# A CIN recommender tower in float32: part of the layer 2 sums of the last two chunks on GpSimd, and layer 3 placed later among the last quads

### What does this kernel compute?

```python
e = stack([tbl_f[ids[:, f]] for f in range(64)], axis=1)         # (512, 64, 16)
x = e
for W, b in ((W0, b0), (W1, b1), (W2, b2)):                      # W: (128, 64*64), (128, 128*64), (128, 128*64)
    z = einsum('bhd,bfd->bhfd', x, e).reshape(B, h * f, d)
    x = einsum('oc,bcd->bod', W, z) + b[None, :, None]
    outs.append(x.sum(axis=2))                                   # (512, 128) of each layer
h = concatenate(outs + [dense_ctx], axis=1)                      # (512, 400)
h = maximum(h @ W_top1 + b_top1, 0)
h = maximum(h @ W_top2 + b_top2, 0)
y = h @ W_top3                                                   # (512, 1)
```

### What was edited?

In chunks 6 and 7 five quads each are scaled by ScalarE out of PSUM into a ring of four SBUF buffers (in the buffers of `prod`, no longer in use by then). GpSimd adds them up in `sums_pool` and adds that to `sums_act` at the start of its fold. The bank of such a quad is free once ScalarE has scaled it. In chunk 7 quad 13 goes from ScalarE to VectorE's own form, so VectorE has quads 0, 3, 6, 9 and 12 to 15 of it, and adds quads 1, 4 and 11. Layer 3 of the first 32 samples, four pieces of 16 fields, stood ahead of quads 5, 7, 9 and 11 of chunk 7; now three stand ahead of quads 9, 13 and 15, and the fourth behind quad 15. Its copy out of PSUM moves behind the last gram's copies, and the MLP's first product moves to another bank.

```diff
-ACT_QUADS_AT = {0: [6, 7, 9, 10, 12, 13, 15], NCHUNKS - 1: [1, 2, 4, 5, 7, 8, 10, 11, 13]}
+ACT_QUADS_AT = {0: [6, 7, 9, 10, 12, 13, 15], NCHUNKS - 1: [1, 2, 4, 5, 7, 8, 10, 11]}
+POOL_QUADS_AT = {NCHUNKS - 2: [2, 5, 8, 11, 14], NCHUNKS - 1: [2, 5, 7, 8, 10]}
+SCALED_RING = 4
...
-L3_AMONG = {5: (0, 4), 7: (4, 8), 9: (8, 12), 11: (12, 16)}
+L3_AMONG = {9: (0, 4), 13: (4, 8), 15: (8, 12)}
...
+        quads_scaled = prod[:, 0:2, :].rearrange("p r (n m) -> p (r n) m", m=BANK)
+        sums_pool = prod[:, 2, 0:BANK]
...
-        hid1_ps = l1_ps[:, P:P + KH1 * BATCH]
+        hid1_ps = z_ps[:, 4, 0:KH1 * BATCH]
...
 (GpSimd)
+            def add_scaled(n):
+                at = POOL_QUADS.index(n)
+                if n == POOL_QUADS[0] or chunk_of(POOL_QUADS[at - 1]) < chunk_of(n):
+                    return
+                pool.wait_ge(scaled_out, at + 1)
+                first = pool_adds(n) == 1 or chunk_of(POOL_QUADS[at - 2]) < chunk_of(n)
+                if pool_adds(n) > 1:
+                    pool.wait_ge(pool_added, pool_adds(n) - 1)
+                nc.gpsimd.tensor_tensor(sums_pool, quads_scaled[:, at % SCALED_RING, :], quads_scaled[:, (at - 1) % SCALED_RING, :] if first else sums_pool,
+                                        ALU.add).then_inc(pool_added, 1)
...
             def fold(k):
                 total = sums_act[:, k % 2, :]
                 pool.wait_ge(scaled_added, act_quads((k + 1) * QUADS))
+                if k in POOL_QUADS_AT:
+                    pool.wait_ge(pool_added, pool_adds(POOL_QUADS[pool_quads((k + 1) * QUADS) - 1]))
+                    nc.gpsimd.tensor_tensor(total, total, sums_pool, ALU.add).then_inc(pool_joined, 1)
+                    pool.wait_ge(pool_joined, list(POOL_QUADS_AT).index(k) + 1)
...
 (VectorE)
-                if n >= ADD_BEHIND and by_act(n - ADD_BEHIND):
+                if n >= ADD_BEHIND and by_both(n - ADD_BEHIND):
                     add_quad(n - ADD_BEHIND)
...
 (ScalarE)
+            def scale_out(n):
+                at = POOL_QUADS.index(n)
+                act.wait_ge(quad_done, n + 1)
+                if at >= SCALED_RING:
+                    act.wait_ge(pool_added, pool_adds(POOL_QUADS[at - SCALED_RING]))
+                for f in range(QUAD):
+                    made = nc.scalar.mul(quads_scaled[:, at % SCALED_RING, f * MAPS:(f + 1) * MAPS], quad_bank(n)[:, f * MAPS:(f + 1) * MAPS], scale_of(n, f))
+                made.then_inc(scaled_out, 1)
...
-                if by_act(n):
+                if by_pool(n):
+                    scale_out(n)
+                elif by_act(n):
                     scale_quad(n)
-                if n == NQUADS - QUADS + max(L3_AMONG) + 1:
-                    store_part3(0)
...
+            store_part3(0)
             store_part3(1)
...
 (TensorE)
+            def bank_free(n):
+                if by_pool(n):
+                    pe.wait_ge(scaled_out, pool_quads(n + 1))
+                elif by_act(n):
+                    pe.wait_ge(scaled_added, act_quads(n + 1))
+                else:
+                    pe.wait_ge(dve_summed, dve_terms(n + 1))
...
             k = NCHUNKS - 1
-            pe.wait_ge(part3_ready, 1)
+            layer3(0, max(end for _, end in L3_AMONG.values()), L3_STEPS)
+            bank_free(NQUADS - 4)
             pe.wait_ge(mlp_in, 16 * 5)
             pe.wait_ge(sum1_done, NBLOCKS)
             hidden1(0)
             hidden1(3)
             make_gram(k, (0, 1, 2, 3))
```

More of the change, by code:

```diff
@@ L107, in by_act, with by_pool, by_both, pool_quads @@
     return n % QUADS in ACT_QUADS_AT.get(chunk_of(n), ACT_QUADS)
+def by_pool(n):
+    return n % QUADS in POOL_QUADS_AT.get(chunk_of(n), [])
+def by_both(n):
+    return by_act(n) and not by_pool(n)
 def act_quads(end):
-    return sum(by_act(n) for n in range(end))
+    return sum(by_both(n) for n in range(end))
+def pool_quads(end):
+    return sum(by_pool(n) for n in range(end))
+POOL_QUADS = [n for n in range(NQUADS) if by_pool(n)]
+def pool_adds(n):
+    done = [pool_quads((k + 1) * QUADS) - pool_quads(k * QUADS) - 1 for k in POOL_QUADS_AT if k < chunk_of(n)]
+    return sum(done) + max(1, pool_quads(n) - pool_quads(chunk_of(n) * QUADS))
 def dve_terms(end):
-    return QUAD * (end - act_quads(end))
+    return QUAD * (end - act_quads(end) - pool_quads(end))
 SET = 32
@@ L218, in dlrm_tower @@
         scaled_ready, scaled_added, act_folded = sem("scaled_ready"), sem("scaled_added"), sem("act_folded")
-        prod_by_pool = sem("prod_by_pool")
+        prod_by_pool, scaled_out, pool_added, pool_joined = sem("prod_by_pool"), sem("scaled_out"), sem("pool_added"), sem("pool_joined")
         chunk_summed, x2_ready = sem("chunk_summed"), sem("x2_ready")
@@ L350, in _ @@
                     product(POOL_PRODUCT_AT[n])
+                if by_pool(n):
+                    add_scaled(n)
             fold(NCHUNKS - 1)
@@ L535, in _ @@
             for n in range(NQUADS - ADD_BEHIND, NQUADS):
-                if by_act(n):
+                if by_both(n):
                     add_quad(n)
@@ L648, in quad @@
                 if n >= Z_BANKS:
[L649 to L652, removed]
+                    bank_free(n - Z_BANKS)
                 if n < WHOLE_QUADS:
```

### What did one profiled run look like?

One profiled execution on the slowest core, in us unless ns is written; L12 is line 12 of the kernel. 1 busy time (PEld: TensorE's weight loads), 2 busy tenths in 40 slices (PEclk: granted clock), 3 DMA queues, 4 the chain that ended last, 5 costly groups with the idle time before them and its releaser, 6 DMA issues.

```text
span 191.1 us, 3246 instructions; the slowest of 8 cores (185.3 to 191.1 us)
## 1 busy us (share of the span) xinstructions
PE 173.1 (91%) x1028; PEld 130.5 (68%) x1028; DVE 136.7 (72%) x353; ACT 108.1 (57%) x355; POOL 90.9 (48%) x100
## 2 busy tenths in 40 slices
PE   0999986999999897999898999999998999997985
PEld 0999964333678675778675787787666667676974
DVE  0125529999999978856798896889899999468000
ACT  2301374945455488658485965956697896471021
POOL 3754752978968994598652895015004013002000
PEclk9999999999999999999999999999999999999695
DMA  5994477470018349910159800000000000000000
GB/s 85 305 311 125 153 226 246 126 210 7 9 56 218 85 171 315 345 57 7 29 105 231 273 8 0 2 0 0 5 0 0 0 0 5 0 3 0 0 3 2
DMA packets 6449, 17.78 MB, mean 93 GB/s; under 512 B 1166, under 2 KB 3215, under 8 KB 5152
## 3 DMA queue, kind: packets, MB, share of 16 engines
q1 hardware_dynamic: 5408, 17.32, 30.4%
q0 software_dynamic: 1024, 0.26, 1.8%
HBM read 17.18 MB, written 0.39 MB: 92 GB/s over the span
## 4 chain that ended last, share of the span: by engine, by line
PE 55%; DVE 27%; issue 7%; ACT 5%; POOL 3%; DMA 2%; DVEq 0%; SPq 0%; ACTq 0%; POOLq 0%
DVE sums_dve L494 11%; PE l_ps L641 10%; PE z_ps L667 10%; PE z_ps L671 8%; PE z_ps L668 8%; PE g_ps L747 6%; DVE sums_act L508 6%; DVE prod L464 4%; ACT z_ps L582 3%; PE z_ps L703 3%; DVE prod L468 3%; PE g_ps L694 2%; PE z_ps L742 2%; PE l_ps L703 2%; DMA consts<-in_consts 2%
## 5 line engine op out<-in xcount | busy, mean ns | idle before, releaser
L582 ACT ACTIVATE z_ps<-z_ps,x0t 128x128 f32<-128x128 f32 x304 | 82.3, 366 | 44.1 <-PE z_ps L671 36.3
L494 DVE SCALAR_TENSOR_TENSOR sums_dve<-z_ps,x0t,sums_dve 128x128 f32<-128x128 f32 x192 | 53.8, 342 | 9.8 <-PE z_ps L671 8.2
L667 PE MATMUL z_ps<-w_high,x_high 128*128 128x512 f32 x112 | 49.7, 443 | 4.1 <-DVE sums_act L508 3.4
L508 DVE TENSOR_TENSOR sums_act<-z_ps,sums_act 128x512 f32<-128x512 f32 x68 | 46.5, 684 | 8.2 <-ACT z_ps L582 6.8
L671 PE MATMUL z_ps<-w_high,x_low 128*128 128x512 f32 x112 | 44.0, 393 | 0.0
L668 PE MATMUL z_ps<-w_low,x_high 128*128 128x512 f32 x112 | 43.9, 392 | 0.0
L273 POOL DMA_INDIRECT emb<-in_table,table_rows x32 | 32.3, 1009 | 16.0 <-issue 7.1
L641 PE MATMUL l_ps<-prod,w 128*128 128x256 f32 x144 | 34.2, 380 | 2.3 <-DVE prod L464 2.0
L641 PEld LDWEIGHTS l_ps<-prod,w 128*128 128x128 f32 x144 | 27.0, 189 | 8.1 <-DVE prod L464 2.4
L667 PEld LDWEIGHTS z_ps<-w_high,x_high 128*128 128x128 f32 x112 | 21.0, 188 | 15.5 <-DVE sums_act L508 9.3
L671 PEld LDWEIGHTS z_ps<-w_high,x_low 128*128 128x128 f32 x112 | 21.0, 188 | 5.0 <-DVE x_low L476 0.2
(11 more groups left out here) (65 smaller groups left out, 129.3 us busy)
## 6 DMA issues: line engine op xcount, KB each, us to landing
w<-in_w SPq DMA_DIRECT2D x8, 1024.0 KB, 6.3
x0f<-x0f_dram SPq DMA_DIRECT2D x6, 512.0 KB, 7.6
x0h<-x0h_dram SPq DMA_DIRECT2D x6, 256.0 KB, 4.6
w<-in_w_first SPq DMA_DIRECT2D x1, 1152.0 KB
prod<-in_w_second SPq DMA_DIRECT2D x1, 1024.0 KB
x0f<-in_wt SPq DMA_DIRECT2D x1, 768.0 KB
emb<-in_table,table_rows POOLq DMA_INDIRECT x32
x0h<-in_wt SPq DMA_DIRECT2D x1, 512.0 KB
```

Of the source, the lines that this page charges most:

```text
L494: nc.vector.scalar_tensor_tensor(total, quad_bank(n)[:, f * MAPS:(f + 1) * MAPS], scale_of(n, f), total if term >= first + 2 else bias1[:, ...
L508: nc.vector.tensor_tensor(total, quad_bank(n), total, ALU.add).then_inc(scaled_added, 1)
L582: made = nc.scalar.mul(term, term, scale_of(n, f))
L667: nc.tensor.matmul(quad_bank(n), high, quad_weights(w1_high, n), start=True, stop=False)
```

### How fast was the old version?

| | us |
|---|---|
| median of three timed runs (lowest, highest) | 194.28 (193.39, 195.02) |
| the profiled execution, its own time | 192.92 |
| span of its slowest core (core 1) in the trace | 191.1 |
| spans of the eight cores | 185.3 to 191.1 |

### Did it help?

Change in run time: -1.2%.

The changed kernel took 191.37 us (median of five runs, 190.69 to 191.59), the kernel before 194.06 us (five runs, 193.39 to 195.02): a ratio of 0.9879, 95% interval 0.9851 to 0.9907. That ratio leaves out slow runs, three of the five of the changed kernel and the profiled one among them, in which cores 0 to 3 ran over 1% longer than cores 4 to 7 at a lower granted clock; the plain ratio of the two medians is 0.986. The profiled execution took 191.32 us; its slowest core, core 0, spans 189.2 us.

The account below looks back on a forecast made before the run. VectorE, freeing PSUM banks, was taken to hold TensorE in chunk 6, then TensorE's own work to bound chunk 7. 194.28 less 1.1 (stalls), 1.1 (last wait) and 0.5 (clock) gave 191.6 us, range 189.7 to 193.7.

Parts of the forecast that it names:

- The stalls: Chunk 6 and first quads of chunk 7: five adds fewer on VectorE end TensorE's idle time there, 1.1 us gained.
- The wait ahead of the last gram: End of chunk 7: a quarter of layer 3 behind the last quad fills TensorE's 1.40 us wait, 1.1 us gained.
- The clock: Layer 3 behind the last gram: about 1 us lost to a 0.71 clock; less idle time may return half, 0.5 us.
- The sum: Whole kernel: 194.28 less 1.1, 1.1 and 0.5 gives 191.6 us; faster by over 1% at 0.62.
- The way to the other side: GpSimd's ten 512-wide operations slow VectorE or delay the last x2t: some 3 us, 197 us; slower by over 1% 0.06.

Follow-up runs that it names:

- GpSimd's quads alone: Changed kernel with its GpSimd quads, but layer 3 of the first samples ahead of quads 5, 7, 9 and 11 of chunk 7 as before: 192.02 us, ratio 0.9970.
- The late places alone: Changed kernel without its GpSimd quads; layer 3's later places, quad 13 on VectorE and the moved bank stay: 191.53 us, ratio 0.9945 to the kernel before.

### Why was the prediction right in the result and wrong in its sizes?

The main cause: the change takes 2.8 us out of TensorE's order of work (2.3 us on cores 0 to 3 in the first measurement) and another 1.4 to 1.8 us out of layer 3 behind the last gram, where the clock now stays up on most cores. In shares: about 1.4 us of stalls behind VectorE in chunks 6 and 7, the 1.40 us wait ahead of the last gram, and the clock. Of these some 4.2 us the first measurement shows only 2.7, because cores 0 to 3 lost time at a lower clock long before the change acts.

**The stalls.** The prediction put 1.1 us of TensorE's 1.6 us of idle time behind VectorE's adds inside chunk 6 and the first quads of chunk 7, and let all of it go. With GpSimd's quads alone the two stretches from late in chunk 5 to the last quad shrank from 11.53 to 10.99 and from 23.46 to 22.62 us, 1.4 us. So the relief works and the sum is near, but partly by luck, as two sizes were wrong. There were 1.37 us of idle time in that part, in three stalls, and the largest, 0.67 us, stayed: it is a wait for a bank that VectorE frees for chunk 5, before the relief begins. Only the stalls of 0.24 and 0.46 us went. And a stall costs more than its idle time: the one of 0.24 us came with 0.63 us between two starts that otherwise lie 0.23 us apart, and 0.34 us to the next one.

**The wait ahead of the last gram.** The prediction said that a quarter of layer 3, moved behind the last quad, fills it, worth 1.1 us. The 1.40 us are gone entirely, and 2.8 us less the 1.4 of the stalls leaves 1.4. The mechanism held and the term was 0.3 us too small.

**The clock.** This step failed in size. The prediction read one core, and of that a row cut off at 120 matmuls and 5.04 us, against 1.08 us for 32 at full clock, called that a loss of 1 us and gave back half. At full clock the 128 matmuls take 3.63 us, not four times 1.0, and the eight cores of before took 5.07 to 6.49 us, 5.65 on average: 2.0 us were lost. After the change the mean was 3.81 us in one profile and 4.23 us in another, so 1.4 to 1.8 us came back where 0.5 was forecast. That the clock hangs on what stands in the wait's place was shown by filling the old wait with six unused matmuls: 3.63 us on all eight cores, and 0.5% (0.2 to 0.8%) off the time with no other edit. With a wait of 1.40 or 1.72 us, layer 3 was slow on all 16 cores looked at; with one of 0.55 us on four of eight; with none at all but the new order on 8 of 24. So a wait of 1.4 us or more was followed by the fall every time, and taking the wait away does not rule the fall out. Whether the clock answers to the idle time or to the small matmuls around it is not shown, since the six matmuls changed both. The Trainium skill, page "TensorE: Matmul & The Clock Gate", section "Part 1: The HAM clock gate", says that the clock gate has two states, 2.4 and 1.2 GHz, beside a third, 13/16 of full speed, that takes a whole die, and that one and the same kernel shows different numbers of slow matmuls from run to run. The traces agree: the granted clock is 1.00 or 0.50 around the last gram, it was 0.81 on all four cores of a die from 30 to 60 us in the first profile of the changed kernel, and that kernel had seven cores at 3.63 us in one profile and five, on another chip, in the other.

**The sum.** 191.6 us was forecast and 191.37 measured, and that closeness is luck: two errors cancel. The terms of the change came to 4.2 us of mean span on a second chip instead of 2.7, and there the kernel went from 192.68 to 189.34 us, a ratio of 0.981 (0.974 to 0.988). In the first measurement the granted clock of cores 0 to 3 was 0.83 between 25 and 60 us, which no part of the change touches and which those cores did not show on the second chip, and the profiled execution was 2.3 us behind at quad 12 of chunk 5. On the second chip cores 4 to 7 had 0.90 to 0.91 in that stretch, with the changed kernel and with a copy of the kernel before that differs only behind the last quad. The prediction had no term for such a fall.

**The way to the other side.** Ten 512-wide operations on GpSimd were feared to slow VectorE or to be late. They took 1.29 us each; VectorE's scaled sums stayed at 342 ns and its 512-wide adds went from 684 to 687 ns. Only the gram in the middle of chunk 7 waited for the longer fold, 0.15 to 0.19 us. The Trainium skill, page "SBUF — State Buffer", section "Who interferes with whom", says that a VectorE instruction contends with GpSimd's reads if both its inputs lie in SBUF and, outside its two-port modes, not if at most one does. VectorE's scaled sums and 512-wide adds have one in PSUM, and the trace agrees, by the times just given; it agrees on the other half too. The sum of two 128-column SBUF tiles ahead of the last `x2t` ran beside GpSimd's fold in the kernel before (from 175.05 to 175.47 us on core 1, the fold's last add from 174.87 to 175.32), and after GpSimd had finished in the changed one. VectorE's groups around the last gram, core 1, before and then after:

```profile
L513 DVE TENSOR_TENSOR sums_dve<-sums_dve 128x128 f32<-128x128 f32 x1 | 0.4, 416 | 0.0
```

```profile
L561 DVE TENSOR_TENSOR sums_dve<-sums_dve 128x128 f32<-128x128 f32 x1 | 0.3, 292 | 0.0
```

416 ns beside GpSimd, 292 ns without it. The next sum of the same size, which makes `x2t` and ran after GpSimd had finished in both kernels, took 292 and 291 ns.

**Are the two edits independent?** No. The late places alone took 1.1 us out of TensorE's order, GpSimd's quads alone 1.1 us, both 2.8 us. Without GpSimd a late layer 3 leaves VectorE no pause in the first half of chunk 7, and TensorE has a new stall of 0.20 to 0.25 us there. Without the late places VectorE gets its four own quads back to back, and the wait ahead of the gram grows to 1.72 us, behind which layer 3 was slow on every core. That a quad that ScalarE used to scale, quad 13 of chunk 7, stayed with VectorE in this run may add to that wait; this was not tested. In the time of the slowest core they were worth 0.55% and 0.3% alone and 1.9% together.

What stays open: why the clock falls on some cores where TensorE's order has no wait, and why cores 0 to 3 of the first chip had the early fall to 0.81 with the changed kernel and not in the profiled execution of the kernel before. Putting a shorter wait back into the changed kernel cost 1.3 to 1.7 us, between the 1.1 us of the path alone and the 3 us that a sure fall would have cost, and settled neither.

### What carries over to other kernels?

A wait of TensorE just ahead of a long run of small matmuls can cost twice, once as idle time (1.40 us here) and once in the clock of what follows (2.0 us here), so price it on all cores from the granted clock and from the length of that run, and fill it with work that must be done anyway. A stall also costs more than the idle time in its brackets, so measure it between starts, and check for each stall whether the bank it waits for is one that the change frees earlier. In this kernel work that only TensorE has to do was best placed where the engine that empties PSUM needs its pauses; relieving that engine and moving the work were worth more together than the sum of each alone, so try such a pair together. Compare kernels by stretches between fixed points of the bounding engine's order and by the mean span of the cores, since the time of the slowest core also carries what happened long before the change.

### What did the runs show of the hardware that was not expected?

- Six matmuls whose output nobody reads, put into a 1.40 us wait, made the kernel faster by 0.5%: the 128 matmuls behind it went from 5.65 to 3.63 us on average.
- What the clock keeps at one place it can lose at the next: with that wait filled, 16 matmuls of the MLP took 3.67 us on one core, with the clock at 0.50, for about 2.0 us at full clock, and 2.6 us on average, for 2.2 before.
- At full clock 128 matmuls of layer 3 in one run took 3.63 us, 28 ns each; the same in groups of 32 among the quads took 1.01 us a group, 32 ns each, with the change of operands at both ends.
- All four cores of a die fell to a granted clock of 0.81 in the middle of a densely busy stretch: cores 0 to 3 of one chip from 30 to 60 us, with TensorE busy 34.44 of the 35 us from 25 on, and at 1.00 from 66 to 70 us. On another chip cores 4 to 7 did so for a part of the same stretch, with a mean of 0.90 to 0.91, in every profiled execution and with either kernel, while cores 0 to 3 had 0.95 to 1.00 there.
